# Graph attention layer: the last h2 tile of each half-head is moved behind the z tiles of the next half-head

## The edit

The last h2 tile (index 5) of a half-head is issued behind the six z tiles of the next half-head, or, after the last half-head of a half, on its own. Split and load of W2's tile 1 move from step 1 to step 7 (the buffer is used until that h2 tile is done). The wait for the zeroed accumulator stands before the first h tile of a half, and a wait for the biased h (`m_u`) before the denominator. The second half's first pair is written out too, on TensorE alone.

```diff
-        W2_AT = {0: 0, 1: 1, 9: 2, 10: 3, 11: 4, 12: 5}
+        W2_AT = {0: 0, 7: 1, 9: 2, 10: 3, 11: 4, 12: 5}
...
-            if j == 0 and i == 0:
-                pe.wait_ge(m_zero, (half + 1) * 6 + S)
...
-        def pe_pair(pe, u0, half):
+        def pe_pair(pe, u0, half, opening=False):
...
                 else:
+                    pe.wait_ge(m_u, at(j, KT, 0))
                     pe.wait_ge(m_sumlow, at(j, 1, 1))
...
                     for k in range(KT):
                         z_tile(pe, at, j, k)
+                if j == 0 and opening:
+                    pe.wait_ge(m_zero, (half + 1) * 6 + S)
+                else:
+                    h2_tile(pe, at, j - 1, KT - 1)
                 h_tile(pe, at, j, 0)
                 h_tile(pe, at, j, 1)
                 for i in range(2, KT):
                     h_tile(pe, at, j, i)
-                    h2_tile(pe, at, j, i - 2, half)
-                h2_tile(pe, at, j, KT - 2, half)
-                h2_tile(pe, at, j, KT - 1, half)
+                    h2_tile(pe, at, j, i - 2)
+                h2_tile(pe, at, j, KT - 2)
...
             for half in range(2):
-                if half == 0:
-                    pe_pair(pe, 0, half)
-                with pe.Fori(half * H + (2 if half == 0 else 0), half * H + H, 2) as u0:
+                pe_pair(pe, half * H, half, opening=True)
+                with pe.Fori(half * H + 2, half * H + H, 2) as u0:
                     pe_pair(pe, u0, half)
+                h2_tile(pe, counter(pe, half * H + H - 1), 0, KT - 1)
```

More of the change, by code:

```diff
@@ L1160, in h_tile, with h2_tile @@
             mm.then_inc(m_h, 1)
-        def h2_tile(pe, at, j, i, half):
+        def h2_tile(pe, at, j, i):
             pe.wait_ge(m_hl, at(j, KT, i + 1))
             pe.wait_ge(m_w2l, at(j, KT, i + 1))
-            if j == 0 and i == 0:
-                pe.wait_ge(m_zero, (half + 1) * 6 + S)
             for a, b in ((hh, w2h), (hh, w2l), (hl, w2h)):
```

## The program it belongs to

```python
h = (x @ W).reshape(n, H, C)
e = jax.nn.leaky_relu(alpha_s[src] + alpha_d[dst], NEG_SLOPE)
m = jax.ops.segment_max(e, dst, num_segments=n)
e = jnp.exp(e - m[dst])
denom = jax.ops.segment_sum(e, dst, num_segments=n)
alpha = e / (denom[dst] + EPS)
msg = h[src] * alpha[:, :, None]
out = jax.ops.segment_sum(msg, dst, num_segments=n)
...
h = gat_layer(x, W1, a_src1, a_dst1, b1, edge_list, concat=True)
h = jax.nn.elu(h)
out = gat_layer(h, W2, a_src2, a_dst2, b2, edge_list, concat=True)   # begins with h @ W2
```

## The kernel as it stood

| | |
|---|---|
| median of 3 runs | 1940.18 us (1939.86 to 1942.32) |
| profiled execution | 1941.39 us, span 1939.6 us |
| TensorE busy | 1777.4 us (92%) |
| VectorE busy | 1474.2 us (76%) |
| ScalarE busy | 770.9 us (40%) |
| TensorE waits for `z_low` in the loops | 13.1 us, 12 times |
| VectorE waits for `ab_rows` in the loops | 47.8 us, 13 times |
| VectorE late at the start of a loop iteration ("issue") | 15.6 us, 5 times |

### One profiled run, no edit

One profiled execution on the slowest core, in us unless ns is written; L12 is line 12 of the kernel. 1 busy time (PEld: TensorE's weight loads), 2 busy tenths in 40 slices (PEclk: granted clock), 3 DMA queues, 4 the chain that ended last, 5 costly groups with the idle time before them and its releaser, 6 DMA issues. The chain is left out here.

```text
span 1939.6 us, 25255 instructions
## 1 busy us (share of the span) xinstructions
PE 1777.4 (92%) x8692; PEld 1188.9 (61%) x8692; DVE 1474.2 (76%) x2532; ACT 770.9 (40%) x1174; POOL 74.7 (4%) x60
## 2 busy tenths in 40 slices
PE   6899988889999999999999999999999999276889
PEld 2344343748576675866757576675857667276549
DVE  7988567887787787787877777787777878879841
ACT  3667224535344353443525344352534435225220
POOL 0000000000000000000000000000000000623300
PEclk9999998999999999999999999999999999688899
DMA  6443002321323312222231222323222331310011
GB/s 240 145 131 106 13 17 71 106 84 58 93 58 109 109 54 87 65 92 95 78 125 57 91 61 93 93 81 94 62 88 59 109 109 57 136 34 0 26 33 66
DMA packets 131207, 159.34 MB, mean 82 GB/s; under 512 B 23128, under 2 KB 98696, under 8 KB 128272
## 3 DMA queue, kind: packets, MB, share of 16 engines
q1 hardware_dynamic: 130048, 154.68, 25.6%
q10 hardware_dynamic: 1040, 3.15, 0.4%
HBM read 150.89 MB, written 6.92 MB: 81 GB/s over the span
## 5 line engine op out<-in xcount | busy, mean ns | idle before, releaser
L1143 PE MATMUL ps<-p_high,xh 128*128 128x512 f16 x720 | 274.8, 382 | 9.6 <-issue 5.7
L1143 PE MATMUL ps<-p_low,xh 128*128 128x512 f16 x720 | 274.5, 381 | 0.0
L1143 PE MATMUL ps<-p_high,xl 128*128 128x512 f16 x720 | 274.3, 381 | 0.0
L1158 PE MATMUL ps<-z_high,w_high 128*128 128x512 f32 x576 | 231.1, 401 | 22.9 <-DVE z_low L651 13.1
L1046 PE MATMUL ps<-dst_hot,src_hot 128*128 128x512 f16 x1024 | 225.3, 382 | 22.5 <-DVE dst_hot L503 16.8
L1158 PE MATMUL ps<-z_high,w_low 128*128 128x512 f32 x576 | 226.4, 393 | 0.0
L1158 PE MATMUL ps<-z_low,w_high 128*128 128x512 f32 x576 | 226.1, 393 | 0.0
L1046 PEld LDWEIGHTS ps<-dst_hot,src_hot 128*128 128x128 f16 x1024 | 100.1, 99 | 147.2 <-issue 22.0
L905 ACT ACTIVATE z_high<-work 128x512 fp32r<-128x512 f32 x96 | 60.5, 630 | 250.3 <-DVE work L647 250.3
L1173 PE MATMUL ps<-w_high,h_high 128*128 128x512 f32 (+1 forms) x768 | 149.2, 336 | 0.4 <-DVE w_low L660 0.4
L1173 PE MATMUL ps<-w_low,h_high 128*128 128x512 f32 (+1 forms) x768 | 149.4, 337 | 0.0
(11 more groups left out here) (235 smaller groups left out, 2973.3 us busy)
## 6 DMA issues: line engine op xcount, KB each, us to landing
w_raw<-in_L_gnn_W_dram SPq DMA_DIRECT2D x196, 384.0 KB, 3.5
wv<-in_L_gnn_W_dram SPq DMA_DIRECT2D x48, 384.0 KB, 3.3
mask_half<-mask_dram SPq DMA_DIRECT2D x16, 1024.0 KB, 8.2
as_row<-logit_rows SPq DMA_DIRECT2D x17, 512.0 KB, 6.1
ab_rows<-ab_dram SPq DMA_DIRECT2D x17, 512.0 KB, 5.0
xt<-in_x_dram ACTq DMA_DIRECT2D x1, 3072.0 KB, 15.4
arow<-in_L_gnn_a_src_dram SPq DMA_DIRECT2D x8, 384.0 KB, 4.8
arow<-in_L_gnn_a_dst_dram SPq DMA_DIRECT2D x8, 384.0 KB, 5.8
```

What stands on the lines that cost most here:

```text
L1143: mm = pe.matmul(bank[(k + 1) % 2], a[:, s, kk], b[j][:, s, :], start=(s == 0 and n == 0), stop=(s == NT - 1 and n == 2))
L1158: mm = pe.matmul(bank[(i + 1) % 2], a[:, i % 2, k, :], b[:, k, :], start=(k == 0 and n == 0), stop=(k == KT - 1 and n == 2))
```

## Measured

The kernel now needs 1.5% more time.

The changed kernel takes 1968.59 us (median of 4 runs, 1968.2 to 1970.6), the kernel before 1940.02 us beside it; the ratio is 1.0149 (95% interval 1.0131 to 1.0166). The profiled span grew from 1939.6 to 1966.9 us, by 27.3 us.

The account below looks back on a forecast made before the run. TensorE and a chain through VectorE were taken to be nearly in balance. Losses of about 14, about 10 and 3.5 to 4 us sum to about 27 us, giving 1966 us, 8 in 10 between 1952 and 1975.

Parts of the forecast that it names:

- The balance: In the loop TensorE and a chain through VectorE nearly balance; in half-head 7 TensorE waits 1.03 us for z_low.
- The stall before the fifth z tile: In half-head 7 TensorE stalls 2.7 us until the third z is scaled; nine such half-heads add about 14 us.
- Half-heads where VectorE starts its loop late: z tile 1 waits for the denominator's read: 3.4 us in each of two half-heads, 1 in three others, about 10.
- The opening: In the opening half-head the first h tile waits for the last memset instead of overlapping it: 3.5 to 4 us.
- The other side: ab_rows comes earlier too, z tiles do not stall, loop waits for z_low (13.1 us) vanish: 1931 us; faster had 0.08.

## Review

### Why the prediction was right

The kernel became slower because the move makes TensorE run ahead of VectorE and stall: this costs 20.5 of the 27.3 us, the opening half-head 5.6 us. The z tiles of a half-head start 4.2 us earlier, but VectorE scales the third z hardly earlier, since it follows a chain of its own: row maxima, a trip through DRAM, the loaded ab_rows, the next weights. In half-head 7 the third z is scaled 23.5 us behind the low part of the weights' sum (a VectorE operation near the end of each half-head), against 24.2 us in the kernel before. The moved h2 tile, which ran while ab_rows was on its way, now stands behind the z tiles that this chain releases. TensorE's waits ahead of z tiles rose from 9.6 to 37.1 us, more than the 10.6 us that the wait for the last z_low fell by. With the deferred h2 tile placed behind the first z tile instead of behind all six, and everything else kept, the loss, each time against the kernel before on the same chip, shrank from 1.49% to 0.38%; with the wait for the zeroed accumulator put back as well, to 0.09% (-0.05 to 0.24%). With that wait put back and the h2 tile left behind all six, it stayed at 1.38%.

- **The balance.** The prediction took TensorE and the chain through VectorE to be nearly in balance, so that covering the wait for the last z_low could bring nothing while the chain stays. Right. When the chain alone was shortened in the kernel before, by making four weight tiles one step later, the kernel ran at 0.9882 of its time, and a half-head took 81.5 us without a wait of TensorE. With the same shift in both kernels the change still cost 22.7 us (1954.12 against 1931.45 us), so its loss is not the wait for ab_rows alone: the opening and the waits for the denominator remain.
- **The stall before the fifth z tile** (tile 4, counted from 0). It was argued that the tile's bank comes free only when the third z is scaled, behind the wait for ab_rows, and that nine half-heads would each grow by 1.5 us, 14 us in all. The release was at the point named: in half-head 7 that z is done at 936.88 and the tile starts at 936.94. The nine grew by 10.4 us, 1.2 us each on average (0.3 to 1.8), measured from one low part of the weights' sum to the next. The stall was put at 2.7 us and measures 1.5 us in that half-head. It is also spread: 0.23 us before z tile 1, 0.38 before z tile 2, 0.88 before z tile 4.
- **Half-heads where VectorE starts its loop late.** Estimated at 10 us for five of them, they grew by 10.4 us, but unevenly: 4.5, 3.1, 0.6, -0.4 and 2.6 us. All five stall for 3.2 to 3.6 us before z tile 1. In the last three the kernel before had lost 2.0 to 2.7 us in TensorE's own loop start, which the changed kernel does not show. What the estimate left out is the clock: behind the first, third and fifth of the five stalls TensorE ran six to eight products at its lower level (1.2 GHz), 1.3 to 1.7 us more. In the kernel before it did so in the third and fourth, behind its own loop starts, so the clock makes the five uneven but adds under 2 us to their sum.
- **The opening.** Put at 3.5 to 4 us, it measures 5.6 us; in proportion this is the term that was mis-sized most. The first h tile starts 4.5 us later (348.20 instead of 343.66), and 14 of its 18 products instead of 8 ran at the lower clock: six more at 0.43 instead of 0.23 us each, 1.2 us. The wait moved alone in the kernel before cost a ratio of 1.0045 (1.0029 to 1.0060), so nothing behind it gave it back.
- **The other side.** The fast outcome needed ab_rows to come earlier along with the z tiles. It hardly did: the row maxima lead to the store of ab 6.7 us behind the low part of the weights' sum in both kernels (half-head 7), and VectorE's wait for ab_rows rose from 47.8 to 75.3 us.

The sum of the terms, 14 + 10 + 4, was close to the 10.4 + 10.4 + 5.6 measured, because a stall put too high met an opening put too low. That 1966 us came within 3 us of the measured time is in part luck.

### What to carry to other kernels

Before work is moved into a gap of one engine, ask what that engine will then reach earlier, and whether the engine that must release it there is earlier too. Here 4.2 us of work covered a wait of about 1 us but opened three others, each at a step of VectorE that did not come earlier by as much, the longest bound to a load; the same work behind the first z tile opened almost none. If a chain through another engine sets the pace, shorten that chain: making four weight tiles one step later, an edit of one line, gave 1.2% in the kernel before.

### What the runs showed of the hardware that was not expected

**A short stall can cost more than its length.** In half-head 4 of the changed kernel TensorE stalls for 3.59 us before z tile 1. The windows around the restart (window, us, busy time and instructions by engine, then the granted clock, DMA share, GB/s):

```profile
663.50:668.00 4.50, 1.11 (x6) 0.29 (x3) 1.06 (x5) 0.00 (x0) 0.00 (x0) 1.00 0.16 5
668.00:671.00 3.00, 2.80 (x8) 1.03 (x9) 2.97 (x2) 0.00 (x0) 0.00 (x0) 0.57 0.00 0
671.00:675.00 4.00, 4.00 (x18) 1.77 (x17) 4.00 (x7) 0.63 (x1) 0.00 (x0) 0.90 0.00 0
```

and the products behind it:

```profile
668.20 0.44 PE L1143 MATMUL ps<-p_high,xh 128*128 128x512 f16 x1 [3.59 <-DVE rden L724]
668.44 0.63 PE L1143 MATMUL ps<-p_low,xh 128*128 128x512 f16 x1
668.86 0.63 PE L1143 MATMUL ps<-p_high,xl 128*128 128x512 f16 x1
```

The granted clock fell to 0.57 in that stretch, the 1.2 GHz level for most of it: products follow each other at 0.43 us instead of 0.216 us, eight of them, about 1.7 us lost. The Trainium skill, in "TensorE: Matmul & The Clock Gate", section "Wait — 56ns, not 53.3ns?", gives 426.7 and 215.7 ns from start to start for 512 columns at the two levels; this trace agrees.

The length of a stall does not tell whether this follows. In the changed kernel it followed stalls of 3.50, 3.56 and 3.59 us and not those of 3.17 and 3.36 us, but in the kernel before it followed a wait of 2.04 us (granted clock 0.50 between 1327.8 and 1330.4 us), and in the run with the opening's wait alone put back it did not follow one of 3.67 us (granted clock 1.00 between 1460 and 1463 us):

```profile
1327.83 0.61 PE L1143 MATMUL ps<-p_high,xh 128*128 128x512 f16 x1 [2.04 <-issue]
1328.23 0.63 PE L1143 MATMUL ps<-p_low,xh 128*128 128x512 f16 x1
...
1460.06 0.39 PE L1143 MATMUL ps<-p_high,xh 128*128 128x512 f16 x1 [3.67 <-DVE work L647]
1460.29 0.38 PE L1143 MATMUL ps<-p_low,xh 128*128 128x512 f16 x1
```

What decides it stays open here.

**The round trip to DRAM was longer on the later chips, where the kernel before was slower too.** The store of ab (L292) and the load that waits for it (L296), in the timeline of SyncE, half-head 15 of the kernel before on the first chip:

```profile
1576.89 0.38 SPq L292 DMA_DIRECT2D ab_dram<-ab  x1
1585.51 0.33 SPq L296 DMA_DIRECT2D ab_rows<-ab_dram  x1
```

and of the same loops, with only the opening's wait moved, on a later one:

```profile
1594.07 0.38 SPq L292 DMA_DIRECT2D ab_dram<-ab  x1
1603.40 0.32 SPq L296 DMA_DIRECT2D ab_rows<-ab_dram  x1
```

The distance is 8.6 us here and 9.3 us there; summed over half-heads 1 to 15, 143.6 and 154.0 us. The span of the second is 20.0 us longer: 5.6 us in the opening, 3.0 us by a later start of it, 9.4 us in the fifteen half-heads, near the 10.4 us by which the round trips grew, and 2.0 us behind them. That the round trip makes the half-heads longer there is read from these two traces; no run changed the store.
